# Twenty-eight rows of each image from six forms per four rows, in a preactivated quantised convolution

**Profile.** The page is one execution under the profiler, slowest core; times in us unless marked ns, Lnnn a source line. Parts: engine busy times, 40 slices in busy tenths (PEclk is TensorE's granted clock), DMA queues, the critical chain, the costliest instruction groups (busy, mean ns, idle before and its releaser), DMA issues.

```text
span 108.1 us, 2073 instructions; the slowest of 8 cores (106.8 to 108.1 us)
## 1 busy us (share of the span) xinstructions
PE 90.2 (83%) x654; PEld 63.9 (59%) x654; DVE 79.5 (74%) x117; ACT 74.6 (69%) x100; POOL 57.7 (53%) x40
## 2 busy tenths in 40 slices
PE   0019972999999988999989639999999999999880
PEld 0019830678758567658855426758767684848460
DVE  4686966889996869966997069835966796980971
ACT  2255664986596698998980798895988879108251
POOL 5120662099994239929999099995010428003900
PEclk9999999579999999999999975999999999999999
DMA  2989999992022004042004200151004200420066
GB/s 36 233 256 293 338 306 319 371 330 122 13 96 106 6 0 191 0 191 109 6 0 191 106 0 0 43 212 51 0 3 191 106 0 6 191 106 0 0 264 224
DMA packets 3898, 13.56 MB, mean 125 GB/s; under 512 B 432, under 2 KB 1072, under 8 KB 3504
## 3 DMA queue, kind: packets, MB, share of 16 engines
q1 hardware_dynamic: 3888, 13.44, 36.1%
HBM read 7.01 MB, written 6.42 MB: 124 GB/s over the span
## 4 chain that ended last, share of the span: by engine, by line
PE 38%; issue 17%; POOL 13%; ACT 11%; DVE 10%; DMA 7%; ACTq 1%; SPq 1%; DVEq 0%; POOLq 0%
PE rows L865 24%; PE mid L896 7%; DMA xt<-in_x 7%; PE rows L909 5%; POOL pairs L386 5%; ACT xn L484 4%; POOL rest L314 4%; POOL pairs L389 3%; DVE rows L672 2%; DVE stats L698 2%; DVE mix L663 2%; ACT unused L433 2%; POOL scale L394 2%; ACT rows L495 1%; PE mid L803 1%
## 5 line engine op out<-in xcount | busy, mean ns | idle before, releaser
L865 PE MATMUL rows<-head,wT 128*128 128x280 f16 (+2 forms) x144 | 37.9, 299 | 6.1 <-POOL rest L314 4.0
L865 PE MATMUL rows<-rest,wT 128*128 128x280 f16 (+2 forms) x144 | 37.8, 298 | 0.0
L386 POOL TENSOR_TENSOR pairs<-xt 128x1008 f32<-128x1008 f32 x8 | 23.3, 2912 | 10.3 <-DVE wclip L721 5.4
L650 DVE SCALAR_TENSOR_TENSOR prest<-pairs,scale,phead 128x2016 f16<-128x2016 f32 x8 | 23.1, 2894 | 0.9 <-ACT phead L510 0.9
L865 PEld LDWEIGHTS rows<-head,wT 128*128 128x128 f16 x144 | 14.9, 104 | 12.1 <-issue 7.6
L909 PE MATMUL rows<-phead,wF 128*128 128x280 f16 (+1 forms) x96 | 21.6, 272 | 0.0
L909 PE MATMUL rows<-prest,wF 128*128 128x280 f16 (+1 forms) x96 | 21.6, 272 | 0.0
L896 PE MATMUL mid<-phead,wF 128*128 128x504 f16 x48 | 18.1, 377 | 0.4 <-DVE prest L650 0.4
L896 PE MATMUL mid<-prest,wF 128*128 128x504 f16 x48 | 18.1, 377 | 0.0
L314 POOL TENSOR_TENSOR rest<-xn,head 128x616 f16<-128x616 f32 x6 | 7.9, 1315 | 18.5 <-ACT xn L484 18.5
L865 PEld LDWEIGHTS rows<-rest,wT 128*128 128x128 f16 x144 | 14.7, 102 | 4.3
(11 more groups left out here) (99 smaller groups left out, 111.9 us busy)
## 6 DMA issues: line engine op xcount, KB each, us to landing
xt<-in_x SPq DMA_DIRECT2D x3, 1568.0 KB, 17.7
out<-xt SPq DMA_DIRECT2D x7, 504.0 KB, 2.7
out<-xt SPq DMA_DIRECT2D x7, 280.0 KB, 2.1
xt<-in_x SPq DMA_DIRECT2D x2, 392.0 KB, 8.6
xt<-in_x SPq DMA_DIRECT2D x1, 588.0 KB, 7.1
out<-xt SPq DMA_DIRECT2D x2, 252.0 KB, 3.1
packed<-in_weights SPq DMA_DIRECT2D x1, 290.0 KB, 2.8
packed<-in_weights SPq DMA_DIRECT2D x1, 288.0 KB, 3.4
```

Of the source, the lines that this page charges most:

```text
L386: gp.tensor_tensor(pairs[:, k % RING, 0:SROWS, :].rearrange("p r w -> p (r w)"), xt[:, i, (lo - 1) * W:(hi - 1) * W], xt[:, i, (lo + 1) * ...
L650: dve.scalar_tensor_tensor(words(prest, u), pairs[:, k % RING, :, :], scale[:, i, :], words(phead, u), ALU.mult, ALU.subtract).then_inc(pr ...
L865: ins = pe.matmul(rows[u % 2][:, b, 0:r1 * W - r0 * W], wT[:, tap, :], part[:, e % 2, r0 + dy:r1 + dy, dx:dx + W], start=(tap == 0 and par ...
```

**Starting point.**

- median of 2 runs: 112.43 us (109.51 and 115.35)
- profiled execution, its own time: 109.66 us
- its span, slowest core: 108.1 us (8 cores: 106.8 to 108.1)
- TensorE busy: 90.2 us (83%), 654 matmuls
- VectorE busy: 79.5 us (74%), 117 instructions
- ScalarE busy: 74.6 us (69%), 100 instructions
- GpSimd busy: 57.7 us (53%), 40 instructions
- HBM traffic: 7.01 MB read, 6.42 MB written

**Reference program.**

```python
def _gn(v, G=32, eps=1e-05):                      # group norm, 4 channels to a group
    g = v.reshape(B_, G, C_ // G, H_, W_)
    m = jnp.mean(g, axis=(2, 3, 4), keepdims=True)
    s = jnp.var(g, axis=(2, 3, 4), keepdims=True)
    return ((g - m) / jnp.sqrt(s + eps)).reshape(v.shape)

def _L0_conv_ref(x, w, gamma, beta, mean, var):
    fact = gamma * jax.lax.rsqrt(var + EPS)
    ws = w * fact[:, None, None, None]
    delta = jnp.max(jnp.abs(ws), axis=(1, 2, 3), keepdims=True) / QMAX
    wq = _quant_ste(ws, delta)                    # clip(round(ws / delta), -128, 127) * delta
    y = jax.lax.conv_general_dilated(x, wq, window_strides=(1, 1), padding=[(1, 1), (1, 1)], ...)
    bias = beta - mean * fact
    y = y + (round(bias / d) * d)[None, :, None, None]      # d = delta per output channel
    return jnp.where(y >= 0, y, SLOPE * y)

x = x + _L0_conv_ref(_gn(x), L0_conv_w, L0_conv_gamma, L0_conv_beta, L0_conv_mean, L0_conv_var)
```

**Modification.** An edge now has 14 rows, computed directly in two pieces of 7 (392 columns, one PSUM bank each). The 28 rows between are one set of seven tiles of four rows: forms 0 and 5 for the tile's first and last row, forms 1 to 4 for all, each `TILES * W` = 392 columns in a bank of its own. The inputs of forms are combinations of rows with factors -4, 2 and -2 (`steps`, `outer`, then `forms`), now nearly all made by VectorE. The outputs are combined with one operand in PSUM and written where the input lies. The first image's group averages take a pivot from the first chunk, and then one matmul in place of two in sequence. GpSimd keeps the steps of images 0 (most), 2 and 3, the clip of the weights and the group scales. VectorE and ScalarE have written-out orders.

```diff
-LIFT = 256.0
+LIFT = 64.0
...
-PAIRS = 9
-SROWS = 2 * PAIRS
-SETS = 2
-RING = 4
-POOL_SETS = (5, 6)
+TILES = 7
+FORMS = 6
+SLOT = {1: 0, 2: 1, 3: 2, 4: 3, 0: 4, 5: 5}
+GROUP_FORMS = ((1, 2), (3, 4), (0, 5))
...
+    SROWS = 4 * TILES
+    EDGE = (H - SROWS) // 2
     EROWS = EDGE + 1
+    HALF = EDGE // 2
+    CF = TILES * W
+    LO, HI = EDGE, EDGE + SROWS
...
+    POOL_TILES = TILES - 1
+    FIRST = (HALF + 1) // 2
+    PIECES = []
+    for e in range(EDGES - 1):
+        PIECES += [(e, 0, HALF), (e, HALF, EDGE)]
+    PIECES += [(EDGES - 1, 0, HALF), (EDGES - 1, HALF, HALF + FIRST), (EDGES - 1, HALF + FIRST, EDGE)]
+    N = len(PIECES)
+    EARLY = ((0, FIRST + 1), (FIRST + 1, HALF + 1), (HALF + 1, EROWS))
...
-        rows = [ctx.enter_context(nc.psum_tensor(f"rows{r}", [P, BANKS, BANK], F32)) for r in range(2)]
-        mid = [ctx.enter_context(nc.psum_tensor(f"mid{m}", [P, 2, BANK], F32)) for m in range(2)]
+        rows = ctx.enter_context(nc.psum_tensor("rows", [P, 2, BANK], F32))
+        acc = ctx.enter_context(nc.psum_tensor("acc", [P, FORMS, BANK], F32))
...
+            def pool_steps(i):
+                image_loaded(gp, i)
+                if i >= 2:
+                    gp.wait_ge(forms_ok[1], 2 * (i - 1))
+                    gp.wait_ge(forms_ok[2], i - 1)
+                steps_of(gp, i, 0, TILES).then_inc(steps_ok[i], 1)
+            gp.wait_ge(ident_ok, 2)
+            for dy, times in enumerate(((1.0, 1.0, 1.0, 1.0), (1.0, -1.0, 2.0, -2.0), (1.0, 1.0, 4.0, 4.0))):
+                for n in range(4):
+                    gp.tensor_scalar(combine[:, dy, n, :], ident[:, :], times[n], None, ALU.mult).then_inc(combine_ok, 1)
             gp.wait_ge(const_ok, 1)
             gp.wait_ge(prep, 1)
             gp.tensor_tensor(rsq[:, :], vareps[:, :], power[:, :], ALU.pow).then_inc(rsq_ok, 1)
+            for n in range(2):
+                half = slice(n * WHALF, (n + 1) * WHALF)
+                gp.wait_ge(wround_ok, n + 1)
+                gp.tensor_scalar(wclip[:, half], wround[:, half], ROUND + QMAX, ROUND - QMAX - 1.0, ALU.min,
+                                 ALU.max).then_inc(wclip_ok, 1)
+            for landed in x0_in[:3]:
+                gp.wait_ge(landed, 16)
+            steps_of(gp, 0, 0, POOL_TILES).then_inc(steps_ok[0], 1)
             group_scale(0)
+            group_scale(1)
+            pool_steps(3)
+            pool_steps(2)
+            group_scale(2)
+            group_scale(3)
...
+            def edge_centred(e):
+                i = e // 2
+                act.wait_ge(centres_ok, i + 1)
+                if e == 2:
+                    act.wait_ge(early_rest, 3)
+                elif e > 2:
+                    act.wait_ge(rest_ok, e - 2)
+                act.activation(xc[:, e % 2, :], edge_pixels(e), ACT.Identity, bias=centres[:, i, 0:1]).then_inc(xc_ok, 1)
+            def edge_head(e):
+                i = e // 2
+                act.wait_ge(scale_ok, i + 1)
                 act.wait_ge(shift_ok, i + 1)
+                if e >= 2:
+                    act.wait_ge(piece_done, pieces_until(e - 2))
+                act.activation(edge_words(head, e), by_row(edge_pixels(e)), ACT.Identity, bias=shift[:, i:i + 1],
+                               scale=scale[:, i:i + 1]).then_inc(head_ok, 1)
+            def form_head(i, g):
                 act.wait_ge(scale_ok, i + 1)
+                act.wait_ge(forms_ok[g], (i + 1) * (1 if g == 2 else 2))
+                if i >= 2:
+                    act.wait_ge(form_done[g], 2 * (i - 1))
+                act.activation(form_words(fhead, i, g), forms[:, i % 2, g, :, :], ACT.Copy,
+                               scale=scale[:, i:i + 1]).then_inc(fhead_ok[g], 1)
...
+            def copy_form1(i):
+                act.wait_ge(form_done[0], 2 * i + 1)
+                if i:
+                    act.wait_ge(mixed_ok, 2 * i)
+                act.activation(form1[:, :], bank_of(1), ACT.Identity, bias=ybias[:, :], scale=k6).then_inc(form1_ok, 1)
+            def copy_form3(i, n):
+                act.wait_ge(form_done[1], 2 * i + 1)
+                if i:
+                    act.wait_ge(evens_ok, 2 * i)
+                act.activation(form3[:, n, :], bank_of(3), ACT.Copy, scale=(k24, k12)[n]).then_inc(form3_ok, 1)
+            def bend_mid(i):
+                act.wait_ge(four_ok, 2 * (i + 1))
+                act.activation(mid_psum().rearrange("p (t f w) -> p f t w", f=2, w=W),
+                               four[:, 1:3, :].rearrange("p f (t w) -> p f t w", w=W), ACT.Prelu,
+                               alpha=SLOPE).then_inc(bent_mid, 1)
+            def bend_ends(i):
+                act.wait_ge(ends_ok, i + 1)
+                act.activation(acc[:, 4:6, 0:CF], acc[:, 4:6, 0:CF], ACT.Prelu, alpha=SLOPE).then_inc(bent_ends, 1)
+            def bend_piece(n):
+                act.wait_ge(piece_done, n + 1)
+                act.activation(piece_psum(n), piece_psum(n), ACT.Prelu, bias=ybias[:, :], scale=yscale,
+                               alpha=SLOPE).then_inc(bent, 1)
...
+            image_squares(1)
+            bend_piece(2)
+            form_head(0, 1)
+            edge_centred(2)
+            image_variance(1)
+            edge_centred(3)
+            image_shift(1)
+            bend_piece(3)
+            edge_head(2)
+            edge_head(3)
+            copy_form1(0)
...
+            chunk_stats(0)
+            dve.wait_ge(bn_ok, 1)
+            dve.bn_aggr(chan0[:, :], stats[:, 0, :]).then_inc(chan0_ok, 1)
+            dve.wait_ge(mfact_ok, 1)
+            dve.tensor_scalar(bias[:, :], par[:, 3:4], mfact[:, :], None, ALU.subtract).then_inc(prep, 1)
...
+            pivot = acc[:, 4, 0:1].broadcast_to([P, 2])
+            dve.tensor_tensor(pivot2[:, :], unlift[:, :], pivot, ALU.mult).then_inc(pivot_ok, 1)
...
+            dve.wait_ge(pivot_ok, 1)
+            dve.scalar_tensor_tensor(devs[:, 0:2], unlift[:, :], chan[:, 0:1], pivot2[:, :], ALU.mult,
+                                     ALU.subtract).then_inc(devs_ok, 1)
+            dve.tensor_scalar(varl[:, :], chan[:, 1:2], LIFT ** -2, GN_EPS * LIFT ** -2, ALU.mult, ALU.add).then_inc(devs_ok, 1)
+            dve.wait_ge(devs_ok, 2)
+            dve.tensor_scalar(devs[:, 2:3], devs[:, 0:1], devs[:, 0:1], varl[:, :], ALU.mult, ALU.add).then_inc(devs_ok, 1)
+            dve.tensor_tensor(pivot6[:, :], signs[:, :], pivot, ALU.mult).then_inc(pivot_ok, 1)
+            dve.wait_ge(prep, 8)
+            dve.tensor_scalar(bint[:, :], bstep[:, :], ROUND, None, ALU.subtract).then_inc(prep, 1)
+            dve.wait_ge(gstat_done, 1)
+            dve.tensor_copy(gstat[:, :], acc[:, 5, 0:3]).then_inc(gstat_ok, 1)
+            dve.wait_ge(gstat_ok, 1)
+            dve.tensor_scalar(gvar[:, 0:1], gstat[:, 0:1], gstat[:, 1:2], gstat[:, 2:3], ALU.mult, ALU.add).then_inc(gvar_ok, 1)
+            dve.wait_ge(pivot_ok, 2)
+            dve.scalar_tensor_tensor(centres[:, 0, :], relift[:, :], gstat[:, 0:1], pivot6[:, :], ALU.mult,
+                                     ALU.add).then_inc(centres_ok, 1)
...
+            def early_centred(n):
+                r0, r1 = EARLY[n]
+                dve.wait_ge(centres_ok, 1)
+                dve.tensor_scalar(xc[:, 0, r0 * W:r1 * W], xt[:, 0, r0 * W:r1 * W], centres[:, 0, 0:1], None,
+                                  ALU.add).then_inc(early_xc, 1)
+            def early_heads(n):
+                r0, r1 = EARLY[n]
+                dve.wait_ge(early_xc, n + 1)
+                dve.wait_ge(scale_ok, 1)
+                dve.tensor_scalar(edge_words(head, 0)[:, r0:r1, :], by_row(xc[:, 0, r0 * W:r1 * W]), scale[:, 0:1], None,
+                                  ALU.mult).then_inc(early_head, 1)
+            def early_rests(n):
+                r0, r1 = EARLY[n]
                 dve.wait_ge(early_head, n + 1)
+                dve.scalar_tensor_tensor(edge_words(rest, 0)[:, r0:r1, :], by_row(xc[:, 0, r0 * W:r1 * W]), scale[:, 0:1],
+                                         edge_words(head, 0)[:, r0:r1, :], ALU.mult, ALU.subtract).then_inc(early_rest, 1)
...
+            def edge_rest(e):
+                i = e // 2
+                dve.wait_ge(xc_ok, e)
+                dve.wait_ge(head_ok, e)
+                dve.wait_ge(scale_ok, i + 1)
+                dve.scalar_tensor_tensor(edge_words(rest, e), by_row(xc[:, e % 2, :]), scale[:, i:i + 1],
+                                         edge_words(head, e), ALU.mult, ALU.subtract).then_inc(rest_ok, 1)
...
+            def image_outer(i):
+                image_loaded(dve, i)
+                if i >= 2:
+                    dve.wait_ge(forms_ok[0], 2 * (i - 1))
+                dve.scalar_tensor_tensor(outer[:, i % 2, :, :], quads(i)[:, :, 0:2 * W], -4.0, quads(i)[:, :, 2 * W:4 * W],
+                                         ALU.mult, ALU.add).then_inc(outer_ok, 1)
+            def ring_free(i, g):
+                if i >= 2:
+                    dve.wait_ge(frest_ok[g], i - 1)
+            def form_1(i):
```

(243 more changed lines are left out.)

893 lines of the change are left out of this document (345 added, 548 removed).

**Effect.** The kernel now needs 5.1% less time.

The kernel after takes 104.21 us (median of 11 runs, 103.88 to 104.47); the ratio to the kernel before is 0.9486, with a 95% interval of 0.9466 to 0.9506: 5.1% faster. In some runs of the kernel before, one die shows a lower clock and the time is near 115 us; every ratio with an interval leaves such runs out, and without them the kernel before takes 109.5 to 110.4 us. The spans of the profiled executions are 108.1 us before and 102.3 us after.

The account below looks back on a forecast made before the run. TensorE bounds the kernel, with VectorE becoming as tight: ends near 92 and 94 us unstarved, plus 7 us mutual waits and 2 to 3 us last stores, given as span 101.5 us; time 103 us, range 98.5 to 109.

Parts of the forecast that it names:

- The start: Before TensorE's first unit: one averaging matmul instead of two in sequence, with ten filler matmuls, starts it about 1 us sooner.
- the slow clock of the first edge: TensorE's first unit: ten filler matmuls ahead of it spare the low granted clock there, 1.8 us.
- The work of TensorE: TensorE's matmuls: twelve groups of 36 matmuls of 392 columns at 6.1 us, 73 us against 76.8, 4 us less.
- VectorE's work: VectorE takes over GpSimd's work: some 76 us behind the first words at 17 us, perhaps 5 us less with GpSimd idle.
- Waits of the two engines on each other: TensorE and VectorE waiting on each other, PSUM pieces of 3 us with only two banks: 7 us added.
- The way to slower: VectorE at old prices stalls TensorE at each image, the clock falling each time, 1.8 us; sum passes 112 us; slower 0.15.

**Why the prediction came out as it did.**

The forecast was 103 us with a range of 98.5 to 109 us, and 104.2 us was measured. The end is right, by luck in part. The start and the slow clock of the first edge came out 6.2 us worse than forecast on the slowest core (3.5 us later instead of 1 us sooner, and 1.7 us instead of none), and the waits of the two full engines on each other 6.3 us better (0.7 us instead of 7). The sum itself has an ambiguity: 7 us of waits and 2 to 3 us of stores give a span of 101.5 us only on top of the 92 us of TensorE; on top of the 94 us that it gives for VectorE, the later of the two, they give 103.5 us. The measured span is 102.3 us.

**Main cause.** The kernel is 5.1% faster because its body, from the first edge to TensorE's last matmul, shrank from 86.4 to 76.8 us on the slowest core. 3.4 us of that are less work for TensorE (76.8 to 73.4 us), 3.7 us are waits for operands that went (4.4 to 0.7 us), and 1.75 us is the slow clock that stood behind the longest of those stalls. The last term is not worth its full size: on the cores whose clock was never slow the waits were longer in its place (5.7 us), and their bodies shrank by 8.7 us (84.8 to 76.1).

Two edits of the kernel before test the first half of this. Clearing GpSimd's differences out of the way of the group scales gave 2.8 us where the clock was not disturbed (1.7 us in the time), dropping 3.4 us of matmuls gave 1.1 us, and both together 3.9 us, which is their sum. With both, the body took 81.5 us: 4.9 of the 9.6 us. The other 4.7 us these two don't bring. At the same work of TensorE (73.4 us) the one body waits 4.5 us and the other 0.7, and this is most of it. What ended those short waits is read from the traces and was not tried by itself. From the variance of the third image to its first edge the kernel after has 9.3 us of matmuls (a piece and a set of forms, 52.5 to 61.8 us), where the kernel before had one set of 5.24 us; and the `rest` words of the edges are now made by VectorE and not by GpSimd. No run separates the two.

**The work of TensorE (a group of 36 matmuls 6.1 us, 73 us in all, 4 us less): right.** 6.07 and 6.17 us, 73.4 us in all, 3.4 us less. But less work for TensorE is not a gain of its own size: the same 3.4 us dropped from the kernel before gave 1.1 us. With another 7.1 us of matmuls taken out of the kernel after, the time did not measurably move (0.9437 and 0.9486 of before, intervals overlapping), and the cores with a full clock gained 2.2 us: VectorE is nearly as tight as TensorE there, as the forecast said.

**The start (1 us sooner by one averaging matmul instead of two): failed.** TensorE's first edge came at 22.3 us, 3.5 us later than before. The step looked at the averages alone and not at what else had moved: the scalings that fill `combine` (a matrix that the weights are multiplied with) went from VectorE, which did eight of them at 0.10 us each, to GpSimd, which has twelve, needs 0.52 us each and has them ahead of the power that the weights' factor waits for. The power was made at 9.56 us instead of 5.70 us. Put back on VectorE, they alone brought the time from 104.2 to 101.4 us (the spans of cores with a full clock by 4.3 us), and the first edge to 18.4 us. Even so it was 0.4 us sooner than before and not 1 us.

**The slow clock of the first edge (1.8 us spared by ten filler matmuls): failed.** On the slowest core it stayed: 1.7 us above 6.07 us, and 2.7 us with the scalings put back. The granted clock there was 0.80 in the first 7.7 us of the body, as it was 0.72 in the first 6.2 us before. It is a matter of the core, though: the first edge had the full clock on five of eight cores (6.37 us), in the kernel before on four of eight. The filler matmuls were never left out by themselves, so that their effect stays open. And the step had a wrong price: in the kernel after, cores with a slow first edge and cores without it ended within 0.3 us of each other.

**VectorE's work (about 76 us behind the first words): right.** It is busy 85.0 us, of which about 10 us lie before 20.5 us. The prices were 1.31 ns an element for `rest` words out of SBUF (1.43 assumed, 10 to 20% less hoped for), and with PSUM 1.23 to 1.32 ns for 784 elements but 1.60 ns for combinations of 392 (1.26 assumed). About 75 us of it stand behind 20.5 us.

**Waits of the two engines on each other (7 us): mis-sized.** TensorE waited 0.7 us in the body. This was the largest term that was wrong. Two PSUM banks for pieces of 3 us were enough: ScalarE's leaky branch and VectorE's addition take 0.64 + 0.56 us for a piece.

**The way to slower (VectorE at old prices, stalls, the clock lost after each): real as a mechanism, and not met.** With thirteen idle subtractions given to GpSimd, which nobody waited for, the kernel took 127.2 us: VectorE's work went from 85.0 to 105.0 us, and the granted clock fell to 0.89 on the slowest core. So a GpSimd that is mostly idle is a condition of this gain, and far more hangs on it than the 5 us that the forecast put on it. The kernel before had a GpSimd as busy (57.7 us) and a VectorE with more slack (79.5 of 108.1 us); that the slack is why it could bear it is an argument and was not tried.

**What to carry to other kernels.**

When work moves to another engine, follow the first instruction of each queue that something else waits for: twelve small operations in front of one power cost 2.8 us of the time here, half as much as the change gained. When VectorE is nearly full, keep GpSimd idle beside its operations out of SBUF, or have one of their operands in PSUM; count that before handing "free" work to GpSimd. Where each of five engines works through a fixed order, work taken from the busiest one pays in part only: 3.4 us of matmuls were worth 1.1 us in the kernel before, with its two long stalls and without them, and 7.1 us of them at most 2.2 us in the kernel after. And look at more than the slowest core: the time is its time, and a lower clock there can hide most of what an edit does, which the cores with a full clock show.

**What the hardware showed that was not expected.**

- GpSimd and VectorE exclude each other for whole operations when VectorE reads both operands from SBUF: 3.04 us instead of 1.03 us for 784 elements beside GpSimd operations of 2.84 us. Even an operation of two elements a partition, `devs`, took 0.95 us instead of 0.22 us and ended with GpSimd's. A subtraction or an addition with one operand in PSUM ran beside GpSimd's at its usual length (624 and 626 ns, 964 and 965 ns on the mean).
- A multiplication of 128x128 float16 by a constant took 0.52 us on GpSimd (twelve in 6.20 us) and 0.10 us on VectorE. The Trainium skill, page "GPSIMD Engine Reference", section "4.1 Engine selection", calls one-input operations there "roughly line-rate"; for tiles of this size the measurement says otherwise.
- The granted clock of the first edge differs from core to core in one execution. In the kernel after it was 1.00 on five cores (6.37 us for the 54 matmuls) and 0.80 to 0.82 on three (7.64 to 7.75 us). With the first edge 4 us sooner five cores had 6.37 us again, one 7.62 us, and two 8.57 and 8.80 us. What decides which core is slow was not found.
